# Second attention: the two key-value heads' products on different partition halves, maximum matmuls alternating between them, and a one-operand chain for the split maxima

## The edit

The 48 rows of products of the second key-value head move from partitions 64 to 111 to partitions 0 to 47. Its rows of maxima go to 64 to 66, its mask rows to 67 to 122, and constant rows fill 48 to 63; its score matmuls read 123 rows instead of 112. The loads of a stack are issued for each key-value head by itself: 12 of key rows, 2 of query rows and 2 of mask rows for a unit, in place of 6, 1 and 1. The twelve maximum matmuls of a unit run in an order in which neighbours belong to different key-value heads. The transposed maxima of the second head land on partitions 64 to 66, and ScalarE copies them in two instructions. VectorE's chain for the split no longer subtracts: it negates a part by a reduction over one element, and sums the parts by reductions.

```diff
--- before.py
+++ after.py
@@ -1115,9 +1115,10 @@
     NP = 6
     VW = ly.hd + 1
     HK = ly.hk
-    PROD = slice(64, 112)
-    ROWS_EXP, ROWS_MASK = 112, 120
-    STACK = 16 * 7
+    PROD, NEG, EYE = (slice(64, 112), slice(0, 48)), (slice(0, 3), slice(64, 67)), (slice(3, 59), slice(67, 123))
+    PAD, ROWS_EXP, ROWS_MASK = (slice(59, 64), slice(48, 64)), (112, 123), 120
+    STACK = 16 * 14
+    MAX_TILES = [(2 * g + h, c) for h in range(2) for c in range(3) for g in range(2)]
     KV_AT = {(0, 1): 0, (0, 3): 1, (1, 2): 2}
     T_AT = {(2, 1): 0, (2, 3): 1, (3, 1): 2}
 
@@ -1149,7 +1150,7 @@
         bkv = sb("bkv", [128, 1])
         ident, identb = sb("ident", [128, 128]), sb("identb", [128, 128], BF16)
         pair_max = [sb(f"pair_max{i}", [128, 4, NCH]) for i in range(2)]
-        neg_max, neg_rest = sb("neg_max", [128, 4]), sb("neg_rest", [128, 4])
+        neg = sb("neg", [128, 4, 3])
         neg_parts = [sb(f"neg_parts{i}", [128, 4, 3], BF16) for i in range(2)]
 
         mx = [pb(f"mx{i}", [128, 512]) for i in range(NCH)]
@@ -1208,27 +1209,30 @@
                 s, u, x, n = w % 4, w % 4, (w // 4) % 2, PB * i + w // 4
                 wait(sp, s_kp, 4 * (n + 1), apart=True)
                 wait(sp, s_scored, SLOTS * (UPI * i + w - 3), apart=True)
-                for r in range(6):
-                    sp.dma_start(stack_k[s][64 + r:112:6, :, 0:LK],
-                                 k_parts[x][16 * u:16 * u + 16, K_PART[r], :]).then_inc(s_stack[s], 16)
-                sp.dma_start(stack_q[s][PROD, :, 0:LQ],
-                             q_stack[u, :, :, bass.ds(n * LQ, LQ)]).then_inc(s_stack[s], 16)
+                for g in range(HK):
+                    first = PROD[g].start
+                    for r in range(6):
+                        sp.dma_start(stack_k[s][first + r:first + 48:6, g, 0:LK],
+                                     k_parts[x][16 * u + g:16 * u + 16:2, K_PART[r], :]).then_inc(s_stack[s], 16)
+                    sp.dma_start(stack_q[s][PROD[g], 4 * g:4 * g + 4, 0:LQ],
+                                 q_stack[u, :, 4 * g:4 * g + 4, bass.ds(n * LQ, LQ)]).then_inc(s_stack[s], 16)
                 wait(sp, s_m2, n + 1, apart=True)
-                sp.dma_start(stack_k[s][3:3 + LQ, :, 0:LK],
-                             mask_p2[x][64:64 + LQ, :].unsqueeze(1).to_broadcast([LQ, HK, LK])).then_inc(s_mrow[s], 16)
+                for g in range(HK):
+                    sp.dma_start(stack_k[s][EYE[g], g, 0:LK], mask_p2[x][64:64 + LQ, :]).then_inc(s_mrow[s], 16)
 
             load_ctx(0, 0)
             sp.wait_ge(s_base, BASES)
             for dst, src in weights:
                 sp.dma_start(dst, src).then_inc(s_weights, 16)
             for s in range(4):
-                sp.dma_start(stack_q[s][3:3 + LQ, :, 0:LQ], eye_d.rearrange("p (h q) -> p h q", h=HU)
-                             ).then_inc(s_weights, 16)
+                for g in range(HK):
+                    sp.dma_start(stack_q[s][EYE[g], 4 * g:4 * g + 4, 0:LQ],
+                                 eye_d.rearrange("p (h q) -> p h q", h=HU)[:, 4 * g:4 * g + 4]).then_inc(s_weights, 16)
             load_mask(0, 0)
             load_ctx(1, 1)
             load_mask(1, 1)
             sp.wait_ge(s_init, MEMSETS)
-            sp.wait_ge(s_rows, 128)
+            sp.wait_ge(s_rows, 256)
 
             def body(i):
                 for v in range(UPI):
@@ -1297,11 +1301,11 @@
         @block.scalar
         def _(act):
             for x in range(4):
-                act.dma_start(stack_k[x][0:3, :, 0:LK], ones_d[0:3].unsqueeze(1).to_broadcast([3, HK, LK])
-                              ).then_inc(s_rows, 16)
-                act.dma_start(stack_k[x][59:64, :, 0:LK], ones_d[4:9].unsqueeze(1).to_broadcast([5, HK, LK])
-                              ).then_inc(s_rows, 16)
-            act.wait_ge(s_weights, 16 * (len(weights) + 4))
+                for g in range(HK):
+                    act.dma_start(stack_k[x][NEG[g], g, 0:LK], ones_d[0:3]).then_inc(s_rows, 16)
+                    pad = PAD[g].stop - PAD[g].start
+                    act.dma_start(stack_k[x][PAD[g], g, 0:LK], ones_d[4:5].to_broadcast([pad, LK])).then_inc(s_rows, 16)
+            act.wait_ge(s_weights, 16 * (len(weights) + 8))
             act.wait_ge(s_init, MEMSETS)
 
             def drain_o(i, v):
@@ -1347,8 +1351,9 @@
                             copy_values(i, b, T_AT[u, ss])
                         if ss == 3 and unit_in(i, v + 1):
                             act.wait_ge(s_mt, UPI * i + v + 2)
-                            nc.scalar.copy(stack_q[(v + 1) % 4][0:3].rearrange("p h q -> p (h q)"),
-                                           ex[0][0:3, :]).then_inc(s_neg, 1)
+                            for g in range(HK):
+                                nc.scalar.copy(stack_q[(v + 1) % 4][NEG[g], 4 * g:4 * g + 4].rearrange("p h q -> p (h q)"),
+                                               ex[0][NEG[g], 256 * g:256 * (g + 1)]).then_inc(s_neg, 1)
 
             iterations(act, body)
             drain_o(NI - 1, UPI - 1)
@@ -1364,21 +1369,26 @@
             for x in range(2):
                 nc.vector.memset(v_sb[x][:, :, :, ly.hd:VW], 1.0).then_inc(s_ones, 1)
                 nc.vector.memset(kv32[x][:, LK:LKP], 0.0).then_inc(s_ones, 1)
-            dve.wait_ge(s_weights, 16 * (len(weights) + 4))
+            dve.wait_ge(s_weights, 16 * (len(weights) + 8))
             dve.wait_ge(s_init, MEMSETS)
             nc.vector.tensor_copy(identb[:], ident[:]).then_inc(s_identb, 1)
 
             def split_max(i, w):
-                g, parts = 4 * (UPI * i + w), neg_parts[w % 2]
+                g, parts = 5 * (UPI * i + w), neg_parts[w % 2]
                 dve.wait_ge(s_mxd, SLOTS * (UPI * i + w + 1))
-                nc.vector.tensor_reduce(neg_max[:], pair_max[w % 2][:], AX.X, ALU.max, negate=True).then_inc(s_nm, 1)
+                nc.vector.tensor_reduce(neg[:, :, 0], pair_max[w % 2][:], AX.X, ALU.max, negate=True).then_inc(s_nm, 1)
                 wait(dve, s_mt, UPI * i + w - 1)
                 nc.vector.tensor_reduce(parts[:, :, 0], pair_max[w % 2][:], AX.X, ALU.max, negate=True).then_inc(s_nm, 1)
                 dve.wait_ge(s_nm, g + 2)
-                nc.vector.tensor_tensor(neg_rest[:], neg_max[:], parts[:, :, 0], ALU.subtract).then_inc(s_nm, 1)
-                nc.vector.tensor_tensor(parts[:, :, 1], neg_max[:], parts[:, :, 0], ALU.subtract).then_inc(s_nm, 1)
+                nc.vector.tensor_reduce(neg[:, :, 1], parts[:, :, 0:1], AX.X, ALU.max, negate=True).then_inc(s_nm, 1)
+                dve.wait_ge(s_nm, g + 3)
+                with nc.allow_low_precision(reason="a part of the split: what it rounds off is in the next part"):
+                    nc.vector.tensor_reduce(parts[:, :, 1], neg[:, :, 0:2], AX.X, ALU.add).then_inc(s_nm, 1)
                 dve.wait_ge(s_nm, g + 4)
-                nc.vector.tensor_tensor(parts[:, :, 2], neg_rest[:], parts[:, :, 1], ALU.subtract).then_inc(s_np, 1)
+                nc.vector.tensor_reduce(neg[:, :, 2], parts[:, :, 1:2], AX.X, ALU.max, negate=True).then_inc(s_nm, 1)
+                dve.wait_ge(s_nm, g + 5)
+                with nc.allow_low_precision(reason="the last part of the split"):
+                    nc.vector.tensor_reduce(parts[:, :, 2], neg[:], AX.X, ALU.add).then_inc(s_np, 1)
 
             def body(i):
                 for v in range(UPI):
@@ -1389,12 +1399,13 @@
                         x = (w // UB) % 2
                         if pair == 0 and w % UB == 0:
                             wait(dve, s_ms, 4 * (PB * i + w // UB) + 1, apart=True)
-                        for c in range(NCH):
-                            wait(dve, s_mxs, SLOTS * (UPI * i + w) + NCH * pair + c + 1, apart=True)
+                        for j in range(NCH):
+                            p, c = MAX_TILES[3 * pair + j]
+                            wait(dve, s_mxs, SLOTS * (UPI * i + w) + NCH * pair + j + 1, apart=True)
                             nc.vector.tensor_tensor_reduce(
-                                out=mx[c][:, 0:CH], in0=mx[c][:, 0:CH], in1=mask_f[x][:, c * CH:(c + 1) * CH],
+                                out=mx[j][:, 0:CH], in0=mx[j][:, 0:CH], in1=mask_f[x][:, c * CH:(c + 1) * CH],
                                 scale=1.0, scalar=-3.4028235e38, op0=ALU.add, op1=ALU.max,
-                                accum_out=pair_max[w % 2][:, pair, c:c + 1]).then_inc(s_mxd, 1)
+                                accum_out=pair_max[w % 2][:, p, c:c + 1]).then_inc(s_mxd, 1)
                         if pair == 3:
                             split_max(i, w)
 
@@ -1402,27 +1413,28 @@
 
         @block.tensor
         def _(pe):
-            pe.wait_ge(s_weights, 16 * (len(weights) + 4))
+            pe.wait_ge(s_weights, 16 * (len(weights) + 8))
             pe.wait_ge(s_init, MEMSETS)
             pe.wait_ge(s_ones, 4)
             pe.wait_ge(s_identb, 1)
 
-            def max_scores(i, w, pair):
```

(22 more changed lines are left out.)

## What the kernel has to compute

```python
q = (hidden_state @ Wq + bq).reshape(b, l, 8, 4, 8).transpose(0, 2, 3, 1, 4)
k = (encoder_hidden_state @ Wk + bk).reshape(b, s, 8, 8).transpose(0, 2, 1, 3)
v = (encoder_hidden_state @ Wv + bv).reshape(b, s, 8, 8).transpose(0, 2, 1, 3)
scores = jnp.einsum('bkgld,bksd->bkgls', q, k) / sqrt(8)
scores = scores + encoder_attention_mask[:, :, None, :, :]
attn = jax.nn.softmax(scores, axis=-1)
out = jnp.einsum('bkgls,bksd->bkgld', attn, v)
```

## The kernel as it stood

| what | value |
|---|---|
| measured time, median of 3 | 3533.32 us |
| profiled execution's own time | 3540.17 us |
| its span | 3538.4 us |
| PE busy | 3222.8 us (91%) |
| VectorE (DVE) busy | 2060.3 us (58%) |
| ScalarE (ACT) busy | 1452.9 us (41%) |
| GpSimd (POOL) busy | 1402.6 us (40%) |
| mean granted TensorE clock | 0.951 |

### One profiled run, no edit

The page is one execution under the profiler, slowest core; times in us unless marked ns, Lnnn a source line. Parts: engine busy times, 40 slices in busy tenths (PEclk is TensorE's granted clock), DMA queues, the critical chain, the costliest instruction groups (busy, mean ns, idle before and its releaser), DMA issues. The chain is left out here.

```text
span 3538.4 us, 102451 instructions
## 1 busy us (share of the span) xinstructions
PE 3222.8 (91%) x43360; PEld 1946.7 (55%) x43360; DVE 2060.3 (58%) x4800; ACT 1452.9 (41%) x3126; POOL 1402.6 (40%) x1106
## 2 busy tenths in 40 slices
PE   2899999999999999788489999999999999999977
PEld 1466655566666656465245555555555555555556
DVE  4344444444444444324277777777777777777745
ACT  0234333333333333311045555555555555555540
POOL 0655554445444444200153434344343434434300
PEclk7999999999999999978789999999999999999985
DMA  5677767667776666411433343334334433433332
GB/s 136 151 160 164 160 158 159 149 148 165 161 161 157 153 153 153 121 42 37 119 103 94 102 109 93 99 105 109 92 100 109 103 93 103 108 92 100 72 89 73
DMA packets 309777, 420.42 MB, mean 119 GB/s; under 512 B 177160, under 2 KB 212616, under 8 KB 309320
## 3 DMA queue, kind: packets, MB, share of 16 engines
q1 hardware_dynamic: 249944, 396.77, 45.7%
q10 hardware_dynamic: 59376, 17.11, 2.3%
HBM read 159.22 MB, written 25.69 MB: 52 GB/s over the span
## 5 line engine op out<-in xcount | busy, mean ns | idle before, releaser
L1394 DVE CUSTOM_DVE_ANT_0 a_mx<-a_mx,a_mask_f 128x500 f32<-128x500 f32 x1536 | 1000.8, 708 | 411.0 <-PE a_mx L1416 411.0
L1342 ACT ACTIVATE a_probs<-a_ex 128x448 f32<-128x448 f32 x1536 | 725.5, 545 | 622.7 <-PE a_ex L1433 622.7
L984 DVE TENSOR_REDUCE a_neg_max<-a_mx 128x1 f32<-128x1500 f32 x256 | 440.4, 1720 | 609.1 <-PE a_mx L1008 609.1
L1430 PE MATMUL a_ex<-a_i,a_stack_m 120*128 120x448 bf16 x1536 | 549.6, 358 | 0.3 <-ACT a_stack_q L1350 0.3
L1433 PE MATMUL a_ex<-a_stack_q,a_stack_k 112*128 112x224 bf16 x3072 | 549.7, 260 | 0.0
L932 ACT ACTIVATE a_probs<-a_ex 128x448 f32<-128x448 f32 x768 | 363.4, 548 | 411.8 <-PE a_ex L1020 411.7
L1416 PE MATMUL a_mx<-a_stack_k,a_stack_q 48*128 48x500 bf16 x1536 | 428.6, 379 | 38.1 <-DVE a_pair_max L1394 23.5
L1074 PE MATMUL a_pj<-a_ctxt,a_w_sb 128*128 128x512 f32 (+1 forms) x768 | 375.0, 611 | 62.6 <-DVE a_identb L953 37.5
L1060 PE MATMUL a_pj<-a_w_sb,a_ctxt 128*128 128x256 f32 (+1 forms) x1536 | 389.7, 397 | 15.6 <-issue 6.2
L1455 PE MATMUL a_pv<-a_probs,a_v_sb 128*9 128x112 f32 x12288 | 401.6, 260 | 0.0
L1433 PEld LDWEIGHTS a_ex<-a_stack_q,a_stack_k 112*128 112x128 bf16 x3072 | 302.8, 99 | 145.2 <-issue 2.7
(11 more groups left out here) (138 smaller groups left out, 3672.1 us busy)
## 6 DMA issues: line engine op xcount, KB each, us to landing
a_stack_k<-a_k_parts SPq DMA_DIRECT2D x384, 375.0 KB
a_ctxt<-in_ctx_t SPq DMA_DIRECT2D x64, 1500.0 KB, 7.8
a_stack_k<-a_mask_p SPq DMA_DIRECT2D x128, 328.1 KB
a_stack_k<-a_k_parts SPq DMA_DIRECT2D x768, 46.9 KB
a_mask_f<-in_amask SPq DMA_DIRECT2D x64, 328.1 KB
o_t<-a_ot_sb ACTq DMA_DIRECT2D x192, 56.0 KB, 2.3
l_ot<-o_t SPq DMA_DIRECT2D x4, 1792.0 KB, 9.4
a_kmask<-in_kmask SPq DMA_DIRECT2D x32, 187.5 KB, 6.6
```

Of the source, the lines that this page charges most:

```text
L984: nc.vector.tensor_reduce(neg_max[w % 2][:, pair:pair + 1], mx[:, :, 0:CH], AX.XY, ALU.max, negate=True).then_inc(s_mxd, 1)
L1342: nc.scalar.activation(probs[(3 * ss + j) % NP][:], ex[j][:, 0:COLS], ACT.Exp).then_inc(s_exp, 1)
L1394: nc.vector.tensor_tensor_reduce(out=mx[c][:, 0:CH], in0=mx[c][:, 0:CH], in1=mask_f[x][:, c * CH:(c + 1) * CH], scale=1.0, scalar=-3.40282 ...
L1430: nc.tensor.matmul(bank[:, 0:COLS], stack_m[b % 2][0:ROWS_MASK, keys], i2[0:ROWS_MASK, :], start=True, stop=False, skip_group_check=True)
```

## Expected

TensorE was taken to set the pace in the second attention, about 12.8 us per unit over 128 units. 3533 - 107 (matmuls) - 35 (chain) + 15 (stack waits) + 10 (start) = 3416 us; predicted 3415, range 3360 to 3475.

## Measured

Change in run time: -3.9%.

The changed kernel takes 3395.94 us (median of 4 runs, 3393.0 to 3398.79), against 3533.4 us before: a ratio of 0.961, 95% interval 0.959 to 0.962, or 137 us less. The profiled execution took 3393.0 us, its span is 3391.2 us, and the mean granted TensorE clock is 0.953 (0.951 before); from 2100 to 2400 us it is 1.00 in both. So the clock has next to no part in it.

A forecast was written before the change was run, and what follows sets the result against it.

The forecast's parts named there:

- a third of the streaming of each of 512 groups: Second attention, maximum matmuls: three streams take the time of two, saving 0.21 us in each quarter of 128 units, 107 us.
- mostly off TensorE's path: VectorE's subtractions: their excess wait was said to delay TensorE little; 35 us counted as saved.
- a wait that reductions don't share: VectorE's subtractions average 735 and 584 ns, a reduction 166; the one-operand chain should avoid the excess.
- the charge for the loads: Added load issues in the second attention: 15 us for waiting units plus 10 us for the start.
- units waiting for their stack: Second attention: units held up until their stack is loaded, put at 15 us more.
- a slower start: Added loads make the start slower, put at 10 us more.
- The queue's issues for a unit: Sync queue: 8.5 + 3.4 = 11.8 us of issuing per unit, just below or at the new pace of 11.7 us.
- the two gains: Savings claimed in the second attention: 107 us from the maximum matmuls and 35 us from VectorE's chain.

## Afterwards

### Why the prediction was right, and the step of it that was wrong

The forecast was 3415 us, within 3360 to 3475, faster with a chance of 0.88; the kernel took 3395.94 us, 137 us less than before.

The main cause is that maximum matmuls on different halves of the partitions stream side by side. With the change complete except that each group of three matmuls shares one half, the kernel took 3493.93 us, 98 us more, and a group held TensorE for 0.74 us instead of 0.52. The forecast had 107 us, a third of the streaming of each of 512 groups. The missing 9 us went to a new wait: the transposed maxima are now copied by two ScalarE instructions, 0.73 us in place of 0.57, and the score matmuls wait for them 0.08 us longer per unit. The Trainium skill, TensorE: Matmul & The Clock Gate, section Part 3: Packing small matmuls — row/col tiling, states that small matmuls on different row groups run concurrently in the array. The 0.74 and 0.52 us agree.

The second cause is VectorE's chain of small steps that splits the maxima. The forecast called its delays mostly off TensorE's path and put 35 us on them. Put alone into the kernel before, it saved 41 us (3494.27 against 3535.45 us); taken out of the changed kernel, it cost 50 us. The mechanism was as forecast, a wait that reductions don't share, and GpSimd is the one waited for: with GpSimd's instructions cut to 8 columns in the kernel before, the two-operand subtractions fell from 0.75 and 0.60 us to 0.16 and 0.17 us and the kernel to 3494.85 us. The size was nearly right. All of the loss was in one unit of four, whose chain met two of GpSimd's long instructions and lasted 4.2 us in the mean: it took 15.66 us, and 14.42 us with the new chain. In the changed kernel, where the group of maximum matmuls is shorter, less delay is enough: with the old chain put back, two units of four are longer, one of them (11.79 us in place of 10.82) after a chain of only 2.0 us. That is why it costs more there.

The step that failed is the charge for the loads: 15 us for units waiting for their stack and 10 us for a slower start, 25 us where the runs show almost nothing. The queue's issues for a unit were put at 11.8 us, with 0.84 us for each of the query and mask loads. A split issue of key rows took 0.66 us, one of query rows 0.44 and one of mask rows 0.80, 10.5 us in all, within a unit of 11.7 us. No unit in the steady part waited for its stack: it still landed 8.0 us (median) ahead of its use, at the least 2.8 us, where it had been 14.7. Only the two waits at the start grew, from 13.8 to 18.7 us. Even these 5 us don't show in the time. The kernel with new chain, rows and loads but the old order took 3493.93 us, the one with the new chain alone 3494.27 us. A gain that the forecast did not have makes up for them, as far as the traces show: the four transposes of the maxima, two of which now land on other partitions, take 0.11 us where they took 0.22, and each unit of that kernel is 0.07 us shorter, 9 us in all.

So the forecast was 20 us too high, nearly all of it by this charge; the two gains, 107 and 35 us, came out as 98 and 41, and these errors almost cancel. The steps 3535 - 41 - 0 - 98 lead to 3396 us, but each is the difference of two neighbouring kernels, so that they must meet the measured time and prove nothing more.

### What to carry to other kernels

Where a contraction needs at most half of the rows, place the operands of neighbouring matmuls on different halves. (In every kernel here the three matmuls of a group wrote three banks, so what one bank would do is not shown.) The gain is read as the time from the group's start to the next group's start, not from the mean of one matmul, which did not change. Very small instructions whose mean is far above their median point to something that holds them: compare where they end with where the other engines' long instructions end. A queue that is busy for nine tenths of a period cost nothing here, because what it loads still landed 2.8 us or more ahead of its use; that margin, not the queue's busy share, is what to look at.

### What was not expected of the hardware

- Subtractions of 4 columns on VectorE lasted up to 3.0 us, ending within 0.03 us of the end of a GpSimd instruction in all 87 long cases of the kernel before, and one-operand reductions beside them never did (mean 162 to 166 ns). With the loads split, 30 of 61 long ones ended 0.8 us before the end of GpSimd's 3.99 us clamp of the mask; why is open. A chain with six one-operand steps was the faster one, though undisturbed it is some 0.3 us longer than the five steps of before.
- Doubling the number of load issues for the same bytes in the kernel before made it 33 us faster (3502.67 against 3535.45 us). Nothing was faster by itself; the two engines' instructions met at other moments, and one unit in four fell from 15.66 to 14.52 us. A change in timing alone can be worth a per cent where instructions collide, and an experiment on one part of a change can show such a shift in place of the part's own cost.
- Issuing a load of half as many key rows took 0.66 us where the full one took 0.71, so two loads of half the size cost nearly twice the issue time.
- Four transposes with 3 result rows each took 0.22 us together when all results went to partitions 0 to 2, and 0.11 us when two of the four went to 64 to 66.
